# First attention of an eight-batch transformer tower: embedding steps of the next batch moved to later bursts, squares taken after the low parts

**Profiler page.** The page is one execution under the profiler, slowest core; times in us unless marked ns, Lnnn a source line. Parts: engine busy times, 40 slices in busy tenths (PEclk is TensorE's granted clock), DMA queues, the critical chain, the costliest instruction groups (busy, mean ns, idle before and its releaser), DMA issues. The chain is left out here.

```text
span 1463.2 us, 26945 instructions
## 1 busy us (share of the span) xinstructions
PE 1197.9 (82%) x9386; PEld 798.8 (55%) x9386; DVE 961.5 (66%) x2604; ACT 995.2 (68%) x1348; POOL 559.8 (38%) x538
## 2 busy tenths in 40 slices
PE   3598898989989898997989995778782499999950
PEld 2344343444444343455877884667672388888830
DVE  4364868686868777757977666787762266666635
ACT  0387687878778787966978994454520499999930
POOL 3422333333232323211100001168877167777660
PEclk9699899999999999979999997788875699999985
DMA  3573554546372828223220300011114467767619
GB/s 89 108 162 103 133 128 114 148 93 153 95 171 81 185 65 179 79 67 130 87 87 27 119 30 12 1 35 45 45 48 154 145 230 245 231 242 254 233 38 344
DMA packets 93162, 180.56 MB, mean 123 GB/s; under 512 B 15597, under 2 KB 64200, under 8 KB 84960
## 3 DMA queue, kind: packets, MB, share of 16 engines
q1 hardware_dynamic: 72832, 129.18, 31.9%
q0 software_dynamic: 17344, 42.68, 8.7%
q10 hardware_dynamic: 2848, 6.95, 1.6%
HBM read 116.96 MB, written 63.12 MB: 123 GB/s over the span
## 5 line engine op out<-in xcount | busy, mean ns | idle before, releaser
L777 ACT ACTIVATE a_probs<-a_psS 128x1024 f32<-128x1024 f32 x512 | 485.0, 1037 | 130.9 <-PE a_psS L862 68.9
L874 PE MATMUL a_psO<-a_probs,a_v 128*32 128x256 f32 x4096 | 289.9, 403 | 1.9 <-DVE a_o_t L1051 1.6
L1288 DVE TENSOR_TENSOR f_g_lo<-f_g,f_g_hi 128x512 fp32r<-128x512 f32 x284 | 194.7, 690 | 142.6 <-ACT f_g L1195 140.9
L2024 POOL DMA_INDIRECT result<-f_out,f_idx x156 | 181.7, 1165 | 98.0 <-issue 60.2
L874 PEld LDWEIGHTS a_psO<-a_probs,a_v 128*32 128x32 f32 x4096 | 110.4, 113 | 142.3 <-issue 96.1
L1580 POOL DMA_INDIRECT queue<-all_row,all_idx x128 | 125.0, 977 | 37.8 <-issue 37.6
L1192 ACT ACTIVATE f_g_hi<-f_psH,all_w 128x512 fp32r<-128x512 f32 x156 | 109.3, 701 | 19.8 <-PE f_psH L72 18.6
L862 PE MATMUL a_psS<-ag_qs,ag_ks 50*128 50x512 f32 x512 | 98.2, 460 | 13.7 <-DMA ag_qs<-a_gparts 6.6
L1195 ACT ACTIVATE f_g<-f_psH,all_w 128x512 f32<-128x512 f32 x156 | 109.2, 700 | 0.0
L862 PE MATMUL a_psS<-a_qs,a_ks 50*128 50x512 f32 x512 | 98.6, 462 | 7.3 <-ACT a_probs L777 5.0
L438 POOL TENSOR_TENSOR ag_rs_f<-ag_veps_f,all_half 128x4 f32<-128x4 f32 x32 | 34.9, 1092 | 162.4 <-DVE ag_veps_f L135 162.4
(11 more groups left out here) (368 smaller groups left out, 2679.6 us busy)
## 6 DMA issues: line engine op xcount, KB each, us to landing
all_w<-experts SPq DMA_DIRECT2D x39, 1026.5 KB, 5.3
experts<-a_split POOLq DMA_DIRECT2D x32, 512.0 KB, 4.5
f_rows<-queue SPq DMA_DIRECT2D x39, 260.0 KB
f_w<-experts SPq DMA_DIRECT2D x8, 1026.5 KB, 5.4
qparts<-a_parts SPq DMA_DIRECT2D x16, 512.0 KB, 4.2
kparts<-a_parts SPq DMA_DIRECT2D x14, 512.0 KB, 3.3
ag_qs<-experts SPq DMA_DIRECT2D x4, 1026.5 KB, 5.2
ag_ks<-experts SPq DMA_DIRECT2D x4, 1026.5 KB, 4.8
```

The costliest lines, as they stand in the source:

```text
L777: nc.scalar.activation(probs[u % NPR][:, :], psS[score_buffer(u)][:, :, :].rearrange("p a n -> p (a n)"), ACT.Exp).then_inc(exp_done, 1)
L874: last = nc.tensor.matmul(psO[32 * g:32 * g + 32, a * HALF:(a + 1) * HALF], v[par][:, 2 * hp + p, kt, :], probs[u % NPR][:, cols:cols + HA ...
L1288: nc.vector.tensor_tensor(g_lo[i][:, n, :], g[:, n, :], g_hi[i][:, n, :].bitcast(F32), ALU.subtract).then_inc(lo_done, 1)
L2024: pool.indirect_dma_start(result, bass.IndirectOffsetOnAxis(ap=idx[i][:, j:j + 1], axis=0), out[i][:, j, :], None, bounds_check=2 * B * S ...
```

**Old kernel.**

| what | value |
|---|---|
| time, median of 3 runs | 1460.55 us (1458.3 to 1476.68) |
| profiled execution: its own time, its span | 1465.5 us, 1463.2 us |
| busy: PE, DVE, ACT, POOL | 1197.9, 961.5, 995.2, 559.8 us |
| exponentials of the first attention (ACT, line 777), x512 | 485.0 us busy, mean 1037 ns |
| idle time of ACT just before them | 130.9 us, of it 68.9 us ended by scores (line 862) |

**Task.**

```python
h = _L0_tok_ref(x, L0_tok_W)                       # 8 x 1024 x 128
h = h + _L0_attn_ref(_layernorm(h), ...)           # the change acts here
h = h + _L0_ffn_ref(_layernorm(h), ...)
h = h + _L1_attn_ref(_layernorm(h), ...)
h = h + _L1_ffn_ref(_layernorm(h), ...)

def _L0_attn_ref(x, Wq, bq, Wk, bk, Wv, bv, Wo, bo, gamma, beta):
    Q = x @ Wq.T + bq ; K = x @ Wk.T + bk ; V = x @ Wv.T + bv
    Q = Q.reshape(B * H, L, dh) ; ...              # 8 heads of 16, each 1024 long
    attn = softmax(einsum('bqd,bkd->bqk', Q, K) * dh ** -0.5)
    context = einsum('bqk,bkd->bqd', attn, V).reshape(B, L, D)
    out = context @ Wo.T + bo + x
    return layernorm(out) * gamma + beta
```

**Change tried.** The steps q0, k0, T1, q1, k1, N0 and N1 move to later bursts; burst 7 and burst 15, the ones in front of the output projections of bursts 8 and 16, now hold no step. The weight splits move to bursts 7, 15, 22 and 27, in all but the last batch. The guard (and TensorE's wait for the count, RESCUE) moves from burst 22 to 25. GpSimd's squares wait for the low part instead of the high part, which removes two semaphores. The order of stores and loads in the sync engine's queue follows the new order of the steps.

```diff
--- before.py
+++ after.py
@@ -517,18 +517,18 @@
         u %= UNITS
         return u % NSC if u < 60 else (0, 1, 2, 1)[u - 60]
 
-    STEPS = {1: ("E", 0), 3: ("E", 1), 5: ("T", 0), 7: ("q", 0), 9: ("k", 0), 11: ("T", 1), 13: ("q", 1), 15: ("k", 1),
-             17: ("N", 0), 19: ("N", 1), 27: ("v", 0), 29: ("v", 1)}
+    STEPS = {1: ("E", 0), 3: ("E", 1), 5: ("T", 0), 9: ("q", 0), 11: ("k", 0), 13: ("T", 1), 17: ("q", 1), 19: ("k", 1),
+             20: ("N", 0), 21: ("N", 1), 27: ("v", 0), 29: ("v", 1)}
     FIRST = [("E", 0), ("E", 1), ("T", 0), ("q", 0), ("k", 0), ("T", 1), ("q", 1), ("k", 1), ("N", 0), ("N", 1), ("v", 0), ("v", 1)]
     LATE = 2
-    SPLIT = [{14: 0, 20: 1, 25: 2, 30: 3}] * (B - 1) + [{5: 0, 12: 1, 16: 2, 21: 3}]
+    SPLIT = [{7: 0, 15: 1, 22: 2, 27: 3}] * (B - 1) + [{5: 0, 12: 1, 16: 2, 21: 3}]
     GATES = {1: "biased", 3: "shift", 7: "sums", 9: "weights", 22: "pooled", 24: "ranks", 25: "choice", 30: "rows"}
     POOLED = {10: (0, 0), 11: (0, 1), 13: (0, 2), 14: (0, 3), 17: (1, 0), 18: (1, 1), 19: (1, 2), 20: (1, 3)}
     PE_TILES = {17: (4, 0), 18: (4, 1), 19: (5, 0), 20: (5, 1)}
     E, HID = ins["w1"].shape[0], ins["w1"].shape[2]
     JOBS = [(stage, e, layer) for stage in range(2) for e in range(E) for layer in range(2)]
     assert len(JOBS) == sum(map(len, SPLIT)) and HID == CH
-    RESCUE = 22
+    RESCUE = 25
     FREE = (score_buffer(2 * RESCUE), score_buffer(2 * RESCUE + 1))
     UPPER = {2: ("moments", 0), 4: ("second", 0), 6: ("score", 0), 10: ("add_bias", 1), 12: ("normal", 1), 18: ("moments", 1), 23: ("second", 1),
              25: ("score", 1)}
@@ -573,11 +573,11 @@
         (tok_in, pe_in, w_in, wsplit, x_in0, x_in1, emb_ps, var_e, root_e, n0_done, nt_ps, nt_done, q_ps, k_ps, v_ps,
          psA_free, cleared, qparts_done, kparts_done, qparts_out, kparts_out, pre_qk, pre_max, gt_ps,
          gparts_done, guard_in, qk_done, exp_done, pv_done, o_evac, staged,
-         sq_done, n_ps, waited, qf_done, kf_done, unsafe_done) = (c.sem(n) for n in (
+         sq_done, n_ps, waited, unsafe_done) = (c.sem(n) for n in (
             "tok_in pe_in w_in wsplit x_in0 x_in1 emb_ps var_e root_e n0_done nt_ps nt_done q_ps k_ps v_ps "
             "psA_free cleared qparts_done kparts_done qparts_out kparts_out pre_qk pre_max gt_ps "
             "gparts_done guard_in qk_done exp_done pv_done o_evac staged "
-            "sq_done n_ps waited qf_done kf_done unsafe_done").split())
+            "sq_done n_ps waited unsafe_done").split())
 
         x_in = (x_in0, x_in1)
         stack_in = [[c.sem(f"stack_in{p}{ch}") for ch in range(CPB)] for p in range(2)]
@@ -649,22 +649,22 @@
 
                     sp.wait_ge(emb_ps, (b + 1) * CPB)
                     load_x(b + 2, par)
+                shared.store_sums(sp, first)
                 if more:
                     store_parts(sp, b + 1, 0, 0)
-                shared.store_sums(sp, first)
+                shared.load_sums(sp, first)
                 if more:
                     store_parts(sp, b + 1, 1, 0)
                     load_parts(sp, b + 1, 1 - par, 0, 0)
-                shared.load_sums(sp, first)
+                    load_parts(sp, b + 1, 1 - par, 1, 0)
+                shared.store_sums(sp, first + 1)
                 if more:
-                    load_parts(sp, b + 1, 1 - par, 1, 0)
                     store_parts(sp, b + 1, 0, 1)
+                shared.load_sums(sp, first + 1)
+                if more:
                     store_parts(sp, b + 1, 1, 1)
                     load_parts(sp, b + 1, 1 - par, 0, 1)
-                shared.store_sums(sp, first + 1)
-                if more:
                     load_parts(sp, b + 1, 1 - par, 1, 1)
-                shared.load_sums(sp, first + 1)
                 shared.store_sums(sp, first + 2)
                 shared.load_sums(sp, first + 2)
 
@@ -703,7 +703,7 @@
                     root_embed(b, ch)
                 elif kind in ("q", "k"):
                     i = "qk".index(kind)
-                    pool.wait_ge((qf_done, kf_done)[i], b * CPB + (ch + 1))
+                    pool.wait_ge((qparts_done, kparts_done)[i], b * CPB + (ch + 1))
                     nc.gpsimd.tensor_tensor(sq[i][ch][:, :], qf[i][:, :], qf[i][:, :], ALU.mult).then_inc(sq_done, 1)
 
             def finish(part, b, half_):
@@ -982,7 +982,7 @@
                     src = qf[i][:, :].rearrange("d (l p t) -> d l p t", p=2, t=P)
                     dve.drain()
                     dve.wait_ge((qparts_out, kparts_out)[i], n * 16)
-                    nc.vector.tensor_copy(hi, src).then_inc((qf_done, kf_done)[i], 1)
+                    nc.vector.tensor_copy(hi, src)
                     dve.drain()
                     nc.vector.tensor_tensor(lo, src, hi.bitcast(F32), ALU.subtract).then_inc((qparts_done, kparts_done)[i], 1)
                 elif kind == "N" and ch == CPB - 1:
```

**Estimate beforehand.** ScalarE's exponentials were taken to pace the first attention, idling when TensorE is late. Removing stalls (28.6 to 36 us) less 3 to 10 us gave about 26 us off: 1434 us, 1420 to 1451 in 8 of 10 cases.

**After the run.** Change in run time: -3.2%.

The kernel after the change takes 1420.68 us (median of 10 runs, 1412.31 to 1426.43) against 1465.34 us before (median of 10 runs, 1458.01 to 1476.68). The ratio is 0.968, 95% interval 0.9641 to 0.9719: faster by 3.2%, 45 us, where 26 us were forecast. The time lies at the lower edge of the range that was given (1420 to 1451 us).

A forecast was written before the change was run, and what follows sets the result against it.

The forecast's parts named there:

- the sum: Forecast total for the first attention: 36 or 28.6 us saved less 3 to 10 us given back, about 26 us off.
- The projections wait because the step in front has just filled psA: Output projections after bursts 7 (q0) and 15 (k1): waits of 28.6 us, 20.2 key and 8.4 query reads, would go.
- The backlog also shrinks.: VectorE before burst 16: less backlog, as burst 14's split follows burst 15's transpose and low parts avoid squares; no size given.
- 3 to 10 us are given back.: Bursts 19 to 21: TensorE may wait for k1's read and square; burst 7's split delays a read; costs 3 to 10 us.
- its factor of 4.0 to 3.21 for one stall: Burst 16: TensorE's 3.21 us stall cost ScalarE about 4.0 us, scaling 28.6 us of waits up to 36 us.
- The other side: VectorE's backlog merely moves: burst 15's transpose and the N1 square hold TensorE 3 to 4 us a batch, ending at 1462 us.

**Why the prediction was right in direction and too small.**

**The main cause.** VectorE, which TensorE's in-order queue waits for, was late, and the change takes that lateness away by three means: the steps of the next batch come later, the weight splits leave the burst in front of a transpose, and GpSimd's squares no longer run beside VectorE's low parts. VectorE's low parts and splits fell from 111.4 to 61.1 us, and ScalarE's idle time before its exponentials from 130.9 to 88.2 us. The prediction priced the first means alone. The steps with the guard and the sync engine's queue in its new order, but splits and squares as before, took 1446.97 us against 1471.02 us, 24 us less, near the 26 us forecast. With the splits moved too it took 1436.71 us, 10 us less, and the squares behind the low parts, the last part of the change, are worth about 11 us more (0.9758 against 0.968 of the time before). Those 21 us or so are what the forecast lacked (45 less 26 is 19).

Taken up the other way, the splits with the queue order took 0.9837 of the time before, with the squares as well 0.9785, and with the steps and the guard it is the change, 0.968. So the splits and squares are worth 1.5% on top of the steps and the queue order, and with the queue order 2.15% without the steps: about a half to two thirds of the gain. The parts overlap, since moving k1 and moving the splits both remove the same stall; the intervals are some 0.4 to 0.7% to either side, so single shares are good to several us. What the queue order and the guard are worth by themselves was not measured.

The 24 us of the steps are near the forecast in part by luck. Of the 28.6 us that the projections had waited, nearly all came back as waits for VectorE's transpose (1.6 us before, 29.2 us in that kernel); by the list of waits, what was gained there lay in others that the sum had left out: 10.4 and 5.2 us of them, told below, are gone in that kernel.

**"The projections wait because the step in front has just filled psA", the PSUM bank that steps and projections share.** The wait was read rightly, 28.6 us of TensorE in front of the projections of bursts 8 and 16, and the change removes it. The reason was wrong for its larger half. In the trace of before the key product was done at about 327 us, but VectorE, which had come out of a low part of 1.77 us at 326.3 us, first ran a weight split of 1.50 + 1.37 us and the transpose out of PSUM, and read the key at 330.01 us. With the splits (and the queue order) moved and k1 still in front of the projection, the wait for key reads was 2.1 us instead of 20.2. With the steps (and the queue order) moved and the split left in front of the transpose, the projection waited no more, yet the weighted sums behind it stood for 3.54 us and ScalarE idled 4.34 us, nearly the 4.59 us of before. The wait for the query reads is another matter: it stayed at 8.3 to 8.4 us in every run in which q0 stood in front of the projection. That one hangs on the place, but moving q0 mostly renamed it: at burst 8 TensorE now waits 1.29 us for the transpose instead of 1.40 us for the query read, and ScalarE idles 1.64 us instead of 1.97. The prediction counted these 8.4 us as saved.

**"The backlog also shrinks."** This was the step that failed: the prediction said that VectorE's backlog shrinks, by the moved split and the moved squares, and gave it no price in its sum. On top of the steps the two are worth 10 and about 11 us, nearly half of the gain. The numbers for it were in the trace of before. The low part of the keys took 1575 ns while a square ran on GpSimd, and that of the queries 1575 ns or, beside GpSimd's additions to the stream, up to 1779 ns, against 692 ns for the same shape (the low part of the transpose) with GpSimd idle. The 32 of them took 51.6 us of VectorE and take 22.2 us after the change, 692 ns each. The squares, put back alone, cost 0.8% of the time. The splits, too, were stretched, beside GpSimd's additions to the stream and a square, which ran from 322.9 to 328.7 us there: 1.50 us for the first half of the split in that place, against a shortest of 0.38 us. The Trainium skill (SBUF — State Buffer, "Who interferes with whom") says that a VectorE instruction with two SBUF inputs contends with a GpSimd instruction that reads SBUF. The trace agrees, with 1575 against 692 ns; GpSimd's square of the keys took 1.04 us in both kernels.

**Waits that the sum left out.** TensorE waited 10.4 us for the low part of the transpose in front of the query products, and 5.2 us for reloaded sums; after the change the first is gone and the second is 0.4 us. Both stood in the waits of before, and only the two waits in front of the projections that end with a read of psA were added up. What they are worth in time is not shown one by one: with splits and squares as before, moving q0, k0, T1 and q1 too took away 18.7 us of such waits and left the time as it was (1446.97 against 1446.80 us).

**"3 to 10 us are given back."** Too little: TensorE's wait for the transpose out of PSUM grew from 1.6 to 17.4 us, 15.8 us, half of it at burst 8 and half at burst 16. The waits that the prediction named for this term, for the read of k1 and the square of k1 in burst 21, do not appear in the trace after.

**The account.** The waits named above fall by 28.6 + 10.4 + 4.8 = 43.8 us and rise by 15.8, 28 net. The 9386 matmuls are 12.0 us shorter in sum. The first exponential starts 3.0 us earlier. Together that is 43 us, near what ScalarE's idle time lost (42.7); it is a bookkeeping of two profiles and not an experiment. Two more waits, both of scores, about cancel: one for an exponential fell from 11.2 to 3.8 us, and a new one of 8.6 us ends by nothing that the profile shows. The 12 us fit TensorE's clock, as the next rows show, though no run changed the clock by itself; the prediction had them in part, in its factor of 4.0 to 3.21 for one stall.

Windows around one stall of the kernel before: us, busy us and instructions of PE, PEld, DVE, ACT and POOL, granted clock, DMA share, GB/s.

```profile
280.00:326.00 46.00, 42.58 (x457) 21.08 (x455) 36.13 (x98) 37.46 (x41) 15.06 (x15) 1.00 0.37 98
326.00:340.00 14.00, 10.79 (x99) 4.99 (x95) 10.91 (x23) 8.47 (x10) 6.14 (x6) 0.88 1.04 232
340.00:355.00 15.00, 13.38 (x158) 5.94 (x160) 8.99 (x25) 13.67 (x16) 3.33 (x7) 1.00 0.59 132
```

And the weighted sums of the kernel before, the first ones after that stall and the next:

```profile
331.83 1.94 PE L874 MATMUL a_psO<-a_probs,a_v 128*32 128x256 f32 x16
...
334.68 1.07 PE L874 MATMUL a_psO<-a_probs,a_v 128*32 128x256 f32 x16
```

The granted clock is 1.00 (2.4 GHz) before and behind and 0.88 in the window with the stall, in part of which TensorE ran at 1.2 GHz; the first weighted sums after its 3.21 us of standing take 1.94 us instead of 1.07. Five other batches have such a stall, of 3.22 to 3.24 us, and 1.74 to 1.94 us behind it. In four windows of 75 us from 130 to 430 us the clock was 0.93, 0.98, 0.98 and 0.93 before, and 1.00 in all four after. The Trainium skill (TensorE: Matmul & The Clock Gate, "HAM oscillation — how this bites in real kernels") describes the same for waits on DMA, matmuls at the lower clock after each of them; here the wait was on VectorE.

**The other side.** Its mechanism, the backlog moving to the transpose, did come, as 17.4 us over the whole attention: two waits of 1.3 us, 2.65 us, in each of six batches and not 3 to 4 us, against far larger savings. The wait for the square in step N1 did not come.

**What to carry to other kernels.**

A wait names the instruction that ended it, not the reason that it came late: look at what the releasing engine did in the microseconds before, and price that too. Where one in-order engine serves another, compare the duration of its instructions with the same shapes elsewhere in the trace; an instruction at twice its shortest time is a collision that another order may remove. A wait that is gone may have passed to the next instruction of the queue: look at what the engine behind idles, not only at the list of waits. Moving work between positions may need the DMA queue's order to move with it: the same splits made the kernel 1.3% slower with the old order of stores and loads, and 1.6% faster with the new one.

**What the runs showed of the hardware.**

A VectorE subtraction of 128x512 elements with both inputs in SBUF took 1575 ns beside a GpSimd square of 1040 ns and 692 ns alone, so that the overlap cost VectorE 0.88 us of the 1.04, and GpSimd nothing that shows (1037 ns beside the subtraction, 1039 ns behind it). Six stalls of TensorE of 3.2 us on VectorE, one in a batch, were each followed by weighted sums of 1.74 to 1.94 us instead of 1.07, and the granted clock around one of them was 0.88; in the kernel without those stalls the program's matmuls took 12.0 us less in sum.
